# Graph attention layer: the moving operands of the products start at multiples of 16 bytes, and both denominator columns ride on the high product

## The diff under test

The pitch of a tile in SBUF goes from 258 words (1032 bytes) to 264 words (1056 bytes). The high part begins at the tile's start plus 528 bytes and the low part at the tile's start, both multiples of 16; before, the high part began at the tile's start and the low part 516 bytes behind it. The low part has 256 columns; the high part has 258, its last two being the high and low f16 halves of e times 32768. Before, each part had 257 columns. The last product of a row tile is now the high one, and within a pair the low one comes first, except in the first pair. The epilogue first copies both denominator columns out of PSUM, adds them, and takes seven small steps where it took five. ScalarE now starts the high parts one VectorE operation earlier.

```diff
+PITCH = 264
+HIGH = PITCH
-EPI_STEPS = 5
+EPI_STEPS = 7
...
-        g_mem = sb("g_mem", [P, SHIFT + NT, NE])
+        g_mem = sb("g_mem", [P, SHIFT + NT, PITCH])
...
+        e_sums = sb("e_sums", [P, 2])
...
-        parts = g_mem[:].rearrange("p t c -> p (t c)").bitcast(F16).rearrange("p (t h c) -> p t h c", h=2, c=NE)
+        slots = g_mem[:].rearrange("p t c -> p (t c)").bitcast(F16).rearrange("p (t c) -> p t c", c=2 * PITCH)
+        low, high = slots[:, :, 0:D], slots[:, :, HIGH:HIGH + D]
+        high_e = slots[:, :, HIGH:HIGH + D + 2]
+        e_high, e_low = slots[:, 0:NT, HIGH + D], slots[:, 0:NT, HIGH + D + 1]
...
-        scaled = y_t[:, :, 0:NV]
+        scaled = y_t[:, :, 0:D]
...
-                    nc.gpsimd.tensor_tensor(scaled[:, half], g_ext[:, t, 0:NV], es[:, bass.ds(t, 1)].to_broadcast([P, NV]),
+                    nc.gpsimd.tensor_tensor(scaled[:, half], g_ext[:, t, 0:D], es[:, bass.ds(t, 1)].to_broadcast([P, D]),
                                             ALU.mult).then_inc(scaled_ready, 1)
                     pool.wait_ge(scaled_ready, g + 1)
-                    nc.gpsimd.tensor_tensor(parts[:, t, 1, 0:NV], scaled[:, half], parts[:, t, 0, 0:NV],
+                    nc.gpsimd.tensor_tensor(low[:, t], scaled[:, half], high[:, t],
                                             ALU.subtract).then_inc(lo_pool, 1)
...
-            def product(bank, slot, t, part):
-
-                return nc.tensor.matmul(acc[:, bank, 0:NV], at[:, slot, t // PACK, :, t % PACK], parts[:, t, part, 0:NV],
-                                        start=(t == 0 and part == 0), stop=(t == NT - 1 and part == 1))
+            def products(bank, slot, t):
+                turned_t = at[:, slot, t // PACK, :, t % PACK]
+
+                def low_product():
+                    return nc.tensor.matmul(acc[:, bank, 0:D], turned_t, low[:, t], start=False, stop=False)
+
+                def high_product():
+                    return nc.tensor.matmul(acc[:, bank, 0:D + 2], turned_t, high_e[:, t], start=(t == 0), stop=(t == NT - 1))
+
+                if t == 0:
+                    high_product()
+                    return low_product()
+                low_product()
+                return high_product()
 
             def direct_products():
 
+                pe.wait_ge(es_ready, 3)
                 pe.wait_ge(transposed, 2 * F)
...
-                            for part in range(2):
-                                mm = product(parity, parity, t, part)
+                            mm = products(parity, parity, t)
...
-                        for part in range(2):
-                            mm = product(bank, slot, t, part)
+                        mm = products(bank, slot, t)
...
-                nc.scalar.activation(parts[:, t, 0, 0:NV], g_ext[:, t, 0:NV], ACT.Copy, scale=es[:, bass.ds(t, 1)]).then_inc(hi_ready, 1)
-
-
-            act.wait_ge(es_ready, 2)
+                nc.scalar.activation(high[:, t], g_ext[:, t, 0:D], ACT.Copy, scale=es[:, bass.ds(t, 1)]).then_inc(hi_ready, 1)
+
+
+            act.wait_ge(es_ready, 1)
...
-            nc.vector.tensor_scalar(g_ext[:, :, D], e[:], 0.0, g_bound[:, 0:1], ALU.mult, ALU.add).then_inc(es_ready, 1)
+            nc.vector.tensor_scalar(e_high, e[:], TOP, None, ALU.mult).then_inc(es_ready, 1)
+            dve.wait_ge(es_ready, 2)
+            nc.vector.scalar_tensor_tensor(e_low, e[:], TOP, e_high, ALU.mult, ALU.subtract).then_inc(es_ready, 1)
...
-                nc.vector.scalar_tensor_tensor(parts[:, t, 1, 0:NV], g_ext[:, t, 0:NV], es[:, bass.ds(t, 1)], parts[:, t, 0, 0:NV],
+                nc.vector.scalar_tensor_tensor(low[:, t], g_ext[:, t, 0:D], es[:, bass.ds(t, 1)], high[:, t],
                                                ALU.mult, ALU.subtract).then_inc(lo_dve, 1)
...
-                nc.vector.tensor_scalar(lonely[:], acc[:, parity, D:NV], 0.0, None, ALU.is_equal).then_inc(epi_step, 1)
-                nc.vector.tensor_scalar(den[:], acc[:, parity, D:NV], TINY, inv_bound[:, 0:1], ALU.max, ALU.mult).then_inc(epi_step, 1)
-                dve.wait_ge(epi_step, EPI_STEPS * i + 3)
+                nc.vector.tensor_copy(e_sums[:], acc[:, parity, D:NE]).then_inc(epi_step, 1)
+                dve.wait_ge(epi_step, EPI_STEPS * i + 2)
+                nc.vector.tensor_scalar(lonely[:], e_sums[:, 0:1], 0.0, None, ALU.is_equal).then_inc(epi_step, 1)
+                nc.vector.tensor_scalar(den[:], e_sums[:, 0:1], e_sums[:, 1:2], TINY, ALU.add, ALU.max).then_inc(epi_step, 1)
+                dve.wait_ge(epi_step, EPI_STEPS * i + 4)
+                nc.vector.tensor_scalar(den[:], den[:], inv_bound[:, 0:1], None, ALU.mult).then_inc(epi_step, 1)
+                dve.wait_ge(epi_step, EPI_STEPS * i + 5)
                 nc.vector.reciprocal(rden[:], den[:]).then_inc(epi_step, 1)
...
```

More of the change, by code:

```diff
@@ L501, in scaled_g @@
                 act.wait_ge(rstd_step, RSTD_STEPS * (g + 1))
-                nc.scalar.activation(g_ext[:, GT * g + n], g_acc[:, n, 0:NE], ACT.Copy, scale=rstd[:, bass.ds(GT * g + n, 1)]).then_inc(g_ready, 1)
+                nc.scalar.activation(g_ext[:, GT * g + n, 0:NE], g_acc[:, n, 0:NE], ACT.Copy, scale=rstd[:, bass.ds(GT * g + n, 1)]).then_inc(g_ready, 1)
             def group(w, k, last=False):
@@ L751, in epilogue @@
                 dve.wait_ge(summed, i + 1)
-                nc.vector.tensor_scalar(lonely[:], acc[:, parity, D:NV], 0.0, None, ALU.is_equal).then_inc(epi_step, 1)
-                nc.vector.tensor_scalar(den[:], acc[:, parity, D:NV], TINY, inv_bound[:, 0:1], ALU.max, ALU.mult).then_inc(epi_step, 1)
-                dve.wait_ge(epi_step, EPI_STEPS * i + 3)
+                nc.vector.tensor_copy(e_sums[:], acc[:, parity, D:NE]).then_inc(epi_step, 1)
[5 more added lines that the diff above has]
+                dve.wait_ge(epi_step, EPI_STEPS * i + 5)
                 nc.vector.reciprocal(rden[:], den[:]).then_inc(epi_step, 1)
                 nc.vector.scalar_tensor_tensor(base, g_mean, lonely[:, 0:1], shifted, ALU.mult, ALU.add).then_inc(epi_step, 1)
-                dve.wait_ge(epi_step, EPI_STEPS * i + 5)
+                dve.wait_ge(epi_step, EPI_STEPS * i + 7)
                 wait(dve, stored[n], 16 * w)
@@ L774, in low_parts @@
                         low_part(UNROLL * w + n)
-            dve.wait_ge(es_ready, 2)
             low_parts(0)
```

## What the kernel has to compute

```python
h = jnp.maximum(_layernorm(x, axis=-1), 0.0)          # x: 8192 x 256, f32
H = h @ W_fc + b_fc                                   # W_fc: 256 x 256
s_src = H @ w_att[:d]
s_dst = H @ w_att[d:]
scores = s_src[:, None] + s_dst[None, :] + b_att
scores = jnp.where(A > 0, scores, NEG_INF)            # A: 8192 x 8192, int32
alpha = softmax(scores, axis=1)
out = x + alpha @ H
```

## Where the time went without the edit

| what | value |
|---|---|
| time, median of 3 | 1082.65 us (1082.65 to 1083.07) |
| the profiled execution's own time | 1081.68 us |
| its span | 1079.9 us |
| PE busy | 1004.4 us (93%) |
| PEld (weight loads) busy | 866.7 us (80%) |
| DVE busy | 732.7 us (68%) |
| ACT busy | 92.8 us (9%) |
| POOL busy | 198.7 us (18%) |
| chain that ended last: share of PE | 84% |
| line 414, products of the row tiles | 8192, mean 274 ns of one, 923.5 us busy |

### Its profile

The page is one execution under the profiler, slowest core; times in us unless marked ns, Lnnn a source line. Parts: engine busy times, 40 slices in busy tenths (PEclk is TensorE's granted clock), DMA queues, the critical chain, the costliest instruction groups (busy, mean ns, idle before and its releaser), DMA issues.

```text
span 1079.9 us, 22391 instructions
## 1 busy us (share of the span) xinstructions
PE 1004.4 (93%) x8582; PEld 866.7 (80%) x8582; DVE 732.7 (68%) x1235; ACT 92.8 (9%) x244; POOL 198.7 (18%) x311
## 2 busy tenths in 40 slices
PE   4788383999999999999999999999999999999997
PEld 3566262888888888888888888888888888888886
DVE  4689399977766666677766666677766666777511
ACT  3567470000000000000000000000000000000000
POOL 3243472211111111111111111110111111100000
PEclk9999687999999999999999999999999999999999
DMA  9941178998888888888888888888888888870000
GB/s 225 244 120 59 32 145 161 223 217 173 173 173 162 160 162 161 163 161 169 175 169 160 163 160 163 160 165 171 175 166 155 167 162 162 162 163 19 19 10 11
DMA packets 60631, 160.34 MB, mean 148 GB/s; under 512 B 6848, under 2 KB 23616, under 8 KB 60608
## 3 DMA queue, kind: packets, MB, share of 16 engines
q0 software_dynamic: 36864, 134.23, 65.4%
q1 hardware_dynamic: 23040, 25.18, 7.7%
q10 hardware_dynamic: 704, 0.66, 0.2%
HBM read 285.87 MB, written 8.39 MB: 272 GB/s over the span
## 4 chain that ended last, share of the span: by engine, by line
PE 84%; DVE 4%; issue 4%; DMA 4%; ACT 1%; POOL 1%; ACTq 0%; DVEq 0%; POOLq 0%; SPq 0%
PE acc L414 83%; DMA g_mem<-x 3%; DMA shift_terms<-L_gnn_b_att 1%; DVE stats L592 1%; PE g_acc L389 1%; ACT g_mem L553 1%; DVE g_mem L744 1%; DVE mask L685 0%; DVE newton L614 0%; DVE late L599 0%; POOL raw L234 0%; DVE mean_var L595 0%; PE turn_acc L380 0%; DVE turned L690 0%; DVE neg_mean L637 0%
## 5 line engine op out<-in xcount | busy, mean ns | idle before, releaser
L414 PE MATMUL acc<-g_mem,turned 128*128 128x257 f16 x8192 | 923.5, 274 | 37.9 <-DVE g_mem L744 14.2
L414 PEld LDWEIGHTS acc<-g_mem,turned 128*128 128x128 fp8e4 x8192 | 802.6, 98 | 159.1 <-issue 31.1
L685 DVE TENSOR_SCALAR mask<-raw 128x2048 fp8e4<-128x2048 bf16 x256 | 294.7, 1212 | 0.0
L234 POOL DMA_DIRECT2D raw<-adj x256 | 139.9, 549 | 669.1 <-DVE mask L685 654.8
L690 DVE STREAM_TRANSPOSE turned<-mask 128x512 int32<-128x512 int32 x256 | 245.6, 1015 | 0.1
L752 DVE TENSOR_SCALAR lonely<-acc 128x1 f32<-128x1 f32 x64 | 10.1, 158 | 288.8 <-PE acc L414 288.8
L389 PE MATMUL g_acc<-w_ext,y_t 128*128 128x258 f32 x256 | 72.2, 406 | 16.2 <-ACT g_mem L502 15.8
L389 PEld LDWEIGHTS g_acc<-w_ext,y_t 128*128 128x128 f32 x256 | 45.5, 198 | 24.8 <-ACT g_mem L502 14.3
L326 POOL TENSOR_TENSOR g_part<-g_part,g_mem 128x1024 f32<-128x1024 f32 x15 | 32.7, 2177 | 62.8 <-ACT g_mem L502 55.6
L380 PE MATMUL turn_acc<-ident,late 128*128 128x128 f32 x128 | 25.5, 282 | 15.7 <-POOL ident L317 11.2
L592 DVE BATCH_NORM_STATS2 stats<-g_mem 128x6 f32<-128x256 f32 x64 | 25.7, 404 | 18.5 <-DMA g_mem<-x 18.4
(11 more groups left out here) (54 smaller groups left out, 94.9 us busy)
## 6 DMA issues: line engine op xcount, KB each, us to landing
raw<-adj POOLq DMA_DIRECT2D x256, 512.0 KB, 9.1
g_mem<-x SPq DMA_DIRECT2D x32, 256.0 KB, 4.6
late<-x SPq DMA_DIRECT2D x64, 128.0 KB, 7.3
out<-late SPq DMA_DIRECT2D x64, 128.0 KB, 7.1
w_ext<-L_gnn_W_fc ACTq DMA_DIRECT2D x1, 256.0 KB, 3.9
wa_b<-L_gnn_w_att ACTq DMA_DIRECT2D x1, 256.0 KB, 5.7
b_all<-L_gnn_b_fc ACTq DMA_DIRECT2D x1, 128.0 KB, 9.7
shift_terms<-L_gnn_b_att ACTq DMA_DIRECT2D x1, 0.5 KB, 12.5
```

The costliest lines, as they stand in the source:

```text
L234: nc.gpsimd.dma_start(raw[q * QP:(q + 1) * QP, F * slot:F * (slot + 1)], adj_quarters[i, q]).then_inc(raw_in[slot], 16)
L414: return nc.tensor.matmul(acc[:, bank, 0:NV], at[:, slot, t // PACK, :, t % PACK], parts[:, t, part, 0:NV], start=(t == 0 and part == 0), ...
L685: nc.vector.tensor_scalar(mask[:, f], raw[:, F * slot + f], 0.0, None, ALU.is_gt, saturate=False).then_inc(masked, 1)
```

## Timing with the edit

The edit saved 1.4% of the run time.

The changed kernel takes 1066.45 us (median of 4, 1065.9 to 1070.75) against 1082.65 us (four runs beside it, 1081.0 to 1083.07); the ratio is 0.9862, with a 95% interval of 0.9834 to 0.9889. It is 16.2 us faster; 1067 us was forecast. The profiled execution is the slowest of the four, 1070.75 us, with a span of 1069.0 us.

The account below looks back on a forecast made before the run. The prediction took TensorE's unbroken run of products from 185 us on as the bound: 1082.65 - 16 (alignment) + 0.3 (last epilogue) - 0.1 (preparation), about 1067 us, with a range of 1049 to 1083 us.

Parts of the forecast that it names:

- The long run of products, one row tile after another, sets the time: From 185 us on TensorE has no idle time up to the last row tile; nearly the whole change is time between products.
- Of the 111.7 ns of a product 107.1 are columns, and the rest, 4.6 ns, is all that the change can take: Long run of products: 257 columns need 107.1 ns; the surplus over 7960 products, 36.6 us in all, bounds the gain.
- Partial first and last lines cost about 2 ns a product: Moving operands of the long run: starting all on 16-byte lines likely saves 2 ns per product, 16 us; a guess.
- The columns stay, so they are worth nothing: Products of the long run: 256 and 258 columns make 2 x 257, so column time does not change.
- strongest counter-case: Long run: surplus is a fixed cost, alignment takes nothing, 258 columns round up, 3.3 us; 1086 us; slower by over 0.2%: 0.10.
- VectorE's longer epilogue of a row tile shows only at the end, plus 0.3 us: Row tile epilogues: two small added operations, about 0.16 to 0.2 us each; only the last of 64 shows, plus 0.3 us.
- the preparation of the parts gains 0.1 us: Preparation of the parts: starts about 0.1 us earlier and works on 256 instead of 257 elements, minus 0.1 us.

## Afterwards

### Why the forecast time was right and its mechanism was not

The main cause of the 16.2 us is the space that the new layout puts between one moving operand and the next. A row tile (128 products, in which 64 tiles of nodes each give a high and a low moving operand) went from 14.320 to 14.027 us; 0.240 us of the 0.293 us come from that space, and 0.053 us from taking 256 and 258 columns instead of twice 257. Over the 62 row tiles that run one after the other this is 14.9 + 3.3 = 18.2 us, of which about 1.2 us are lost again at the ends. Before, operands of 514 bytes lay 516 bytes apart, and three of four began in the 16-byte line of SBUF in which the one before them had ended; each of these shared lines cost 2.5 ns. With the 257 columns kept, their starts still 0, 4, 8 and 12 bytes into a line, and only 18 bytes of space between them, the kernel took 1068.69 us instead of 1082.45 us (the time of the kernel before beside these runs), and a row tile 14.080 us instead of 14.320 us: 240 ns for 96 shared lines, 2.5 ns each. With the new column counts in the old layout, where two of four operands share a line, it took 1074.8 us and 14.180 us for a row tile.

Point by point:

- **The long run of products, one row tile after another, sets the time: right.** TensorE was full in every stretch of it before and after; 128 products went from 14.320 to 14.027 us, 62 x 0.293 = 18.2 us.
- **Of the 111.7 ns of a product 107.1 are columns, and the rest, 4.6 ns, is all that the change can take: right as a bound.** By the start times a product took 111.88 ns and the run has 62 x 128 = 7936 of them, so the rest was 4.8 ns, or 38 us in all, where the prediction had 36.6 us from 7960 products. About half of it, 2.3 ns, went. The other 2.5 ns stay in every layout without shared lines: 109.17 ns for 256 columns (106.7 at 2.4 GHz, the granted clock being 1.00) and 110.0 ns for 258 (107.5). The Trainium skill, "TensorE: Matmul & The Clock Gate", section "Back-to-back issue gap", gives N / 2.4 + 2.5 ns at full clock for the gap of an isolated product of N columns. The traces, in a stream with a weight load beside each product, show the same for 256 and 258 columns; for 257 they show 110.0 ns where this rule gives 109.6.
- **Partial first and last lines cost about 2 ns a product: this step failed, although its number came out near the 2.3 ns measured.** With all 4096 high operands moved to 4 bytes behind a line, the kernel kept its row tile of 14.027 us. With 257 columns on a line, each operand touched 33 lines as before and yet took 110.0 ns in place of 111.9. So neither where an operand begins in a line nor how many lines it touches had a price; the line that it shares with the one before had. The 2.3 ns are 3/4 x 2.5 = 1.88 ns for shared lines and 0.42 ns for columns. That every operand began on a line was a side effect of a layout that also had gaps, and the size agreed by luck: a guess of 2 ns happened to lie near. The Trainium skill, "SBUF — State Buffer", section "Specifications (TRN2)", has 16-byte lines and a penalty for each crossing to a new line; the 16 bytes agree with which neighbours cost here, while a price per line touched is not what these runs show.
- **The columns stay, so they are worth nothing: wrong by 3.3 us.** 257 columns take as long as 258 (both products with 258 in the old layout: 1082.69 us, ratio 1.0001, and the same 14.320 us for a row tile). Two products of 257 therefore cost 220.0 ns and the pair of 256 and 258 costs 219.17 ns: 0.83 ns for each of 62 x 64 pairs, 3.3 us. The prediction's strongest counter-case was that 258 columns behind 256 would round up and cost 3.3 us; it is the 257 that took as long as 258, so the new pair gained that much.
- **VectorE's longer epilogue of a row tile shows only at the end, plus 0.3 us, and the preparation of the parts gains 0.1 us: the wrong sign at the front.** The last epilogue grew by 0.44 us. The first one grew by 0.45 us and shows as well, as TensorE stood 14.6 us until its end; and the first low part came 0.27 us later behind the scale of e, with the two halves of e made in between. Together the change gave back 1.2 us by these two traces, not 0.2. Over eight traces the part at the front is 0.5 us in the mean, with 0.6 to 0.7 us between kernels that have the same operations there.

The sum with measured sizes: 18.2 - 1.2 = 17.0 us, against 16.2 us between medians, with runs of one kernel 1 to 5 us apart.

What stays open is what in the chip makes a shared line cost 2.5 ns. In every run the operand next in memory was also the next to be read, but for the first pair of a row tile in the new order, where one shared line of 64 is too few to tell. No run put the products in another order or the operands in other places of memory with the same layout. So it is not shown whether the second read of the same line is what waits, or whether the cost would stay if other products came between. Nor was a gap between a row's last and the next row's first operand varied.

### What to carry to other kernels

Where many products with moving operands of some 512 bytes a partition run back to back at full clock, leave a gap so that no operand begins in the 16-byte line in which the one before it ended; packing operands of 514 bytes at 516 bytes cost 1.7% of a product's time here, and a start off the line by itself cost nothing. Try an even number of columns: 257 cost as much as 258 here, the only odd count that was run. When a layout change moves several things at once (start, gap, count), vary each alone before crediting one, and read prices from sums over a whole period of the pattern and not from single gaps.

### What the runs showed of the hardware that was not expected

- Each moving f16 operand that began in the 16-byte line in which the one before it ended cost 2.4 to 2.5 ns (96 of 128: 240 ns for a row tile; 64 of 128: 153 ns).
- It is lines of 16 bytes that count, by the sums over a row tile. With stretches of 8 bytes no operand would share one in the old layout with 256 and 258 columns, and it cost 153 ns. With stretches of 32 bytes 64 of 128 operands of 257 columns would share one where all begin on a 16-byte line, and 48 where they lie 18 bytes apart; both took 14.080 us for a row tile, 110.0 ns for a product, the same as 258 columns without any shared line.
- The distance alone, at one price, does not fit. In the old layout 2 bytes lie between operands of 257 columns and none between operands of 258, and both cost 240 ns for a row tile; with 256 and 258 columns 0 and 4 bytes lie between them in turn, and if that price fell due for the distance of 0 alone it would be 120 ns, and for both 240 ns. Measured were 153 ns; 64 shared lines at 2.5 ns are 160 ns.
- The start of a moving operand 0, 4, 8 or 12 bytes into a line had no price: 14.080 us for a row tile of 257 columns with all at 0 and with all four mixed.
- 257 columns took 110.0 ns, as many as 258; 256 took 109.17 ns.
